# Attention block on one core: two heads per step, batched value products, row maxima from high parts

## What was changed

A step now holds two heads (a pair) with 512 queries each, where it held one head with 1024 queries; the score products keep their number and sizes. The value products of four steps are issued together, every fourth step, from five buffers of `prob` where there were two. The product for the row maxima takes the high parts alone: a head's 64 rows, on the lower row half for the even head and on the upper half for the odd one, and the two products of a pair stand next to each other in the order of work. The denominators are made as rows by a product of 64 columns of ones with the sums; ScalarE copies them to `den`, VectorE takes reciprocals in four chunks and one multiplication from PSUM into `o_cat`. The transposes, the trip of the reciprocals through DRAM, the copies out of `pv` and GpSimd's multiplication are gone. VectorE works through the jobs in their listed order, where it had an order of its own.

```diff
-STEPS = NH * TT
-LAG = 2
+NG = NPAIR * NHALF
+STEPS = NG * TT
+BATCHED = 4
+NPROB = 5
+NCHUNK = 4
...
-NO_BANK = ("statistics", "scale", "normalize")
+NO_BANK = ("statistics", "scale", "normalize", "reciprocal", "divide")
...
-            job0, job1 = ("max", h, qt, 0), ("max", h, qt, 1)
+    def maxima(g, steps):
+
...
+        for j, s in enumerate(steps):
+            both = [("max", g, j, 0), ("max", g, j, 1)]
             if s in second:
-                behind[s] = [job0, *behind[s][:1], job1, *behind[s][1:]]
+                behind[s] = both + behind[s]
                 continue
-            ahead[s].append(job0)
-            behind[s].insert(len(behind[s]) if s + 1 in second else 0, job1)
+            ahead[s] += both
...
+    for g in range(2, NG):
+        at = TT * (g - 1) - 2
+        maxima(g, range(at, at + TT))
+        behind[at + TT].append(("max_row", g))
...
-    for h in range(NH - 1):
-
-        at = 8 * h + 10
+    for g in range(NG - 1):
+
+        at = TT * g + 10
         behind[at] = ahead[at] + behind[at]
-        ahead[at] = [("denominator", h)]
-        behind[at + 1].append(("reciprocal_row", h))
+        ahead[at] = [("denominator", g)]
+        for c in range(NCHUNK):
+            behind[at + 1 + c].append(("reciprocal", g, c))
+        behind[at + NCHUNK].append(("divide", g))
...
-        def with_maxima(job, h, qt, before=()):
-
-            first, second = [[("max", h, qt, i)] for i in range(NHALF)]
-            if job[0] == "out" and job[1] > 0:
-                return whole(job, first, [], second)
-            return whole(job, list(before), first, second)
-
-        tail += whole(("v", 0)) + with_maxima(("v", 1), 0, 5) + [("denominator", NH - 1)]
-        tail += with_maxima(("v", 2), 0, 6) + with_maxima(("v", 3), 0, 7, [("reciprocal_row", NH - 1)])
+        def with_maxima(job, g, j):
+
+            return whole(job, [], [("max", g, j, e) for e in range(2)])
+
...
+        tail += [("reciprocal", last, c) for c in range(2, NCHUNK)] + [("divide", last)]
...
-        prob = sb("prob", [P, 2, L])
+        prob = sb("prob", [P, NPROB, L])
         key_sum = sb("key_sum", [P, 2, L])
-        recip = sb("recip", [P, TT])
-        recip_t = sb("recip_t", [TT, P])
-        side = sb("side", [P, L])
+        den = sb("den", [P, HALF])
...
+
+            pair, rest = divmod(s, NHALF * TT)
+            return pair, rest // TT, rest % TT, s // TT
+
+        def slot_of(pair, e):
+            return 2 * (pair % (NSLOT // 2)) + e
...
-                    mm = pe.matmul(bank, q_twin[:, h % NSLOT, tile(qt)], k_stack[:, h % NSLOT, half(i)],
+                        count = 16 if late else 16 * (QK_ITEMS - 1 + NHALF)
+                        pe.wait_ge(s_second_hi[late], (image_of(body, job) * NPAIR + (pair + 1)) * count)
+                    slot, qt, i = slot_of(pair, e), late * (TT // 2) + j // NHALF, j % NHALF
+                    rows = slice(D * e, D * e + D)
+                    mm = pe.matmul(bank, q_twin[rows, slot, tile(qt)], k_stack[rows, slot, half(i)],
                                    start=True, stop=True)
...
                 elif kind == "denominator":
 
...
-                    for qt in range(TT):
-                        mm = pe.matmul(bank[:, qt:qt + 1], key_sum[:, h % 2, tile(qt)], ones[:, 0:1],
+                    g = job[1]
+                    pe.wait_ge(s_sum, body.b * (NG * NSUM) + NSUM * (g + 1))
+                    for e in range(2):
+                        mm = pe.matmul(bank[D * e:D * e + D, :], ones[:, :], key_sum[:, g % 2, half(e)],
                                        start=True, stop=True)
-                elif kind == "reciprocal_row":
-
-
-                    pe.wait_ge(s_o, body.b * NH + (job[1] + 1))
-                    made = ("denominator", job[1])
-                    if body.bank(made) != body.bank(job):
-                        pe.wait_ge(s_taken[body.bank(made)], body.done(made))
-                    mm = pe.transpose(bank[0:TT, 0:P], recip[:, :], ident[:, :])
...
-                h, kt = s // TT, s % TT
-                slot = h % NSLOT
+                pair, i, kt, g = at_step(s)
...
-                for i in range(NHALF):
-                    pe.matmul(scores[:, s % 2, half(i)], k_stack[:, slot, tile(kt)], q_twin[:, slot, half(i)],
+                for e in range(2):
+                    slot = slot_of(pair, e)
+                    pe.matmul(scores[:, s % 2, half(e)], k_stack[:, slot, tile(kt)], q_twin[:, slot, half(i)],
                               start=True, stop=False)
-                for i in range(NHALF):
-                    mm = pe.matmul(scores[:, s % 2, half(i)], k_aug[:, slot, tile(kt)], q_aug[:, slot, half(i)],
+                for e in range(2):
+                    slot = slot_of(pair, e)
+                    mm = pe.matmul(scores[:, s % 2, half(e)], k_aug[:, slot, tile(kt)], q_aug[:, slot, half(i)],
                                    start=False, stop=True)
...
-            def step_pv(b, s):
-                h, kt = s // TT, s % TT
-                if kt == 0 and h > 1:
-                    pe.wait_ge(s_o, b * NH + h - 1)
-                v = v_all[:, kt, D * h:D * h + D]
-                pe.wait_ge(s_exp, b * STEPS + (s + 1))
-                for i in range(NHALF):
-                    mm = pe.matmul(pv[D * i:D * i + D, h % 2, :], v, prob[:, s % 2, half(i)],
-                                   start=(kt == 0), stop=(kt == TT - 1))
-                mm.then_inc(s_pv, 1)
+            def steps_pv(b, first_step):
+                for s in range(first_step, first_step + BATCHED):
+                    pair, _, kt, g = at_step(s)
+                    if kt == 0 and g > 1:
+                        pe.wait_ge(s_o, b * NG + g - 1)
+                    pe.wait_ge(s_exp, b * STEPS + (s + 1))
+                    for e in range(2):
+                        mm = pe.matmul(pv[D * e:D * e + D, g % 2, :], v_all[:, kt, pair * P + D * e:pair * P + D * e + D],
+                                       prob[:, s % NPROB, half(e)], start=(kt == 0), stop=(kt == TT - 1))
+                    mm.then_inc(s_pv, 1)
...
-                            step_pv(body.b, s - LAG + last_pv.index(n))
+                        steps_pv(body.b, s - BATCHED)
+                    for job in ahead:
                         do(body, job)
-                    if LAG <= s < STEPS:
-                        step_pv(body.b, s - LAG)
+                    if 0 < s < STEPS and s % BATCHED == 0:
+                        steps_pv(body.b, s - BATCHED)
                     for job in behind:
...
+                if kind == "denominator":
+                    g = job[1]
+                    if g > 0:
+                        act.wait_ge(s_o, body.b * NG + g)
+                    act.activation(den[:, :], bank, ACT.Copy).then_inc(taken, 1)
...
-                if s >= 2:
-                    h, kt = (s - 2) // TT, (s - 2) % TT
-                    act.wait_ge(s_pv, b * STEPS + (s - 1))
-                    act.wait_ge(s_sum, b * (NH * NSUM) + NSUM * h + max(kt, 1))
-                act.activation(prob[:, s % 2, :], scores[:, s % 2, :], ACT.Exp, scale=SCALE).then_inc(s_exp, 1)
+                if s >= NPROB:
+                    g, kt = (s - NPROB) // TT, (s - NPROB) % TT
+                    act.wait_ge(s_pv, b * STEPS + (s - NPROB + 1))
+                    act.wait_ge(s_sum, b * (NG * NSUM) + NSUM * g + max(kt, 1))
+                act.activation(prob[:, s % NPROB, :], scores[:, s % 2, :], ACT.Exp, scale=SCALE).then_inc(s_exp, 1)
...
+                    _, g, j, e = job
...
+                    col, i = e * (TT // 2) + j // NHALF, j % NHALF
+                    dve.tensor_reduce(mx[:, col, i:i + 1], bank, AX_X, ALU.max).then_inc(taken, 1)
+                    if j == TT - 1 and e == 1:
...
-                if kind == "denominator":
-                    dve.reciprocal(recip[:, :], bank[:, 0:TT]).then_inc(taken, 1)
+                if kind == "reciprocal":
+                    _, g, c = job
+                    if c == 0:
+                        made = ("denominator", g)
+                        dve.wait_ge(s_taken[body.bank(made)], body.done(made))
+                    dve.reciprocal(den[:, tile(c)], den[:, tile(c)]).then_inc(s_recip, 1)
+                if kind == "divide":
+                    g = job[1]
+                    pair, i = divmod(g, NHALF)
+                    dve.wait_ge(s_pv, body.b * STEPS + TT * (g + 1))
+                    dve.wait_ge(s_recip, body.b * (NG * NCHUNK) + NCHUNK * (g + 1))
+                    dve.tensor_tensor(o_cat[:, pair, half(i)], pv[:, g % 2, :], den[:, :], ALU.mult).then_inc(s_o, 1)
...
-            def take_o(b, h):
-                rows = slice(D * (h % 2), D * (h % 2) + D)
-                dve.wait_ge(s_pv, b * STEPS + TT * (h + 1))
-                dve.tensor_copy(o_cat[rows, h // 2, half(0)], pv[0:D, h % 2, :])
-                dve.tensor_copy(o_cat[rows, h // 2, half(1)], pv[D:P, h % 2, :]).then_inc(s_o, 1)
...
-                late = []
```

(172 more changed lines are left out.)

47 lines of the change are left out of this document (15 added, 32 removed).

## The program it belongs to

```python
g = (g - mean) * jax.lax.rsqrt(var + EPS)           # 32 groups
qkv = group_norm(xf, gamma, beta) @ w_qkv + b_qkv
q, k, v = (heads(q) * factor, heads(k) * factor, heads(v))
scores = jnp.einsum('bhqd,bhkd->bhqk', q, k)
attn = jax.nn.softmax(scores, axis=-1)
out = jnp.einsum('bhqk,bhkd->bhqd', attn, v)
h = out @ w_out + b_out
return (xf + h).reshape(B, H, W, C)
```

## The kernel as it stood

| what | value |
|---|---|
| median time | 5219.84 us |
| time of the profiled execution | 5233.11 us |
| its span | 5231.4 us |
| PE busy | 5026.2 us (96%) |
| DVE busy | 2347.8 us (45%) |
| ACT busy | 1641.9 us (31%) |
| POOL busy | 2603.2 us (50%) |
| mean granted TensorE clock | 0.971 |

### Its profile

How to read it: one execution, slowest core, us unless ns; L and a number is a source line. 1 busy time by engine, 2 the same in 40 slices (tenths; PEclk the granted TensorE clock), 3 DMA queues, 4 the chain that set the end, 5 groups by cost and what they waited for, 6 DMA issues and landing times. The chain is left out here.

```text
span 5231.4 us, 55554 instructions
## 1 busy us (share of the span) xinstructions
PE 5026.2 (96%) x17224; PEld 2382.3 (46%) x17224; DVE 2347.8 (45%) x3560; ACT 1641.9 (31%) x2081; POOL 2603.2 (50%) x1178
## 2 busy tenths in 40 slices
PE   6999999999999999999999999999999999999998
PEld 2444444444444444444444444444444444444444
DVE  3443534445344453444534445354453534435353
ACT  1332323323233232323323233232332323323232
POOL 0554535546355453554535455454553535545355
PEclk8999999999999999999999999999999999999998
DMA  2111111111111111111111111111111111111111
GB/s 62 28 41 45 33 55 25 41 49 32 55 29 39 43 33 53 33 41 37 35 54 35 47 29 37 49 37 50 26 35 51 35 53 25 41 45 33 51 27 43
DMA packets 111308, 211.07 MB, mean 40 GB/s; under 512 B 17664, under 2 KB 19712, under 8 KB 110976
## 3 DMA queue, kind: packets, MB, share of 16 engines
q1 hardware_dynamic: 110976, 206.90, 14.5%
HBM read 105.13 MB, written 34.08 MB: 27 GB/s over the span
## 5 line engine op out<-in xcount | busy, mean ns | idle before, releaser
L871 POOL TENSOR_TENSOR key_sum<-key_sum,prob 128x1024 f32<-128x1024 f32 x768 | 1822.2, 2373 | 1300.6 <-ACT prob L682 1299.6
L767 DVE TENSOR_REDUCE mx<-spare 128x1 f32<-128x512 f32 x2048 | 1402.4, 690 | 1963.6 <-PE spare L554 1956.0
L682 ACT ACTIVATE prob<-scores 128x1024 f32<-128x1024 f32 x1024 | 1047.1, 1024 | 2079.2 <-PE pv L599 1979.4
L599 PE MATMUL pv<-prob,v_all 128*64 128x512 f32 x4096 | 1134.0, 633 | 14.7 <-ACT prob L682 14.7
L554 PE MATMUL spare<-k_stack,q_twin 128*128 128x512 f32 x2048 | 1072.7, 530 | 53.3 <-ACT recip_t L674 22.6
L497 PE MATMUL spare<-xn,wqkv 128*128 128x512 f32 x2048 | 1032.5, 616 | 7.4 <-ACT xn L646 4.5
L554 PEld LDWEIGHTS spare<-k_stack,q_twin 128*128 128x128 f32 x2048 | 389.7, 193 | 1066.7 <-issue 582.9
L585 PE MATMUL scores<-q_twin,k_stack 128*128 128x512 f32 x2048 | 798.4, 472 | 0.2 <-DMA q_aug<-neg_max 0.2
L588 PE MATMUL scores<-q_aug,k_aug 65*128 65x512 f32 x2048 | 659.0, 403 | 0.0
L868 POOL TENSOR_TENSOR key_sum<-prob 128x1024 f32<-128x1024 f32 x128 | 301.8, 2358 | 708.3 <-ACT prob L682 698.7
L497 PEld LDWEIGHTS spare<-xn,wqkv 128*128 128x128 f32 x2048 | 368.6, 191 | 427.7 <-issue 324.9
(11 more groups left out here) (56 smaller groups left out, 2023.8 us busy)
## 6 DMA issues: line engine op xcount, KB each, us to landing
xt<-in_x SPq DMA_DIRECT2D x128, 256.0 KB, 2.7
k_aug<-k_stack SPq DMA_DIRECT2D x128, 256.0 KB, 3.1
q_twin<-q_twin SPq DMA_DIRECT2D x128, 256.0 KB, 3.0
side<-recip_dram SPq DMA_DIRECT2D x128, 256.0 KB, 3.5
prob<-in_x SPq DMA_DIRECT2D x128, 256.0 KB, 2.7
out<-prob SPq DMA_DIRECT2D x128, 256.0 KB, 2.0
wqkv<-in_w_qkv SPq DMA_DIRECT2D x4, 768.0 KB, 7.4
q_aug<-neg_max SPq DMA_DIRECT2D x128, 4.0 KB
```

Source lines behind the costliest of these rows:

```text
L599: mm = pe.matmul(pv[D * i:D * i + D, h % 2, :], v, prob[:, s % 2, half(i)], start=(kt == 0), stop=(kt == TT - 1))
L682: act.activation(prob[:, s % 2, :], scores[:, s % 2, :], ACT.Exp, scale=SCALE).then_inc(s_exp, 1)
L767: dve.tensor_reduce(mx[:, qt, i:i + 1], bank, AX_X, ALU.max).then_inc(taken, 1)
L871: pool.tensor_tensor(total, total, prob[:, s % 2, :], ALU.add).then_inc(s_sum, 1)
```

## Timing with the edit

The edit cost 23.2% of the run time.

The changed kernel takes 6437.4 us (median of 4 runs, 6414.22 to 6447.76), against 5221.65 us (4 runs) for the kernel before: 1.232 times as long, 95% interval 1.229 to 1.236. It is 1216 us slower. The prediction's sum gives 440 us slower, and the 5620 us that it states are 400 above the kernel before; it does not say where the 40 us between them went.

What follows compares the result with a forecast made beforehand. The prediction took TensorE, busy through almost the whole attention loop, to bound the kernel. A gain of about 470 us against a loss of about 910 gave net +440; it stated 5620 us, 8 in 10 between 5080 and 6050.

Steps and rivals of the forecast that it cites:

- The prediction's sum: Whole kernel: a loss of about 910 us from new waits against a gain of about 470 us from shorter work, net +440.
- These waits: TensorE's new waits for banks: 370 us behind projections, 290 us where a projection holds one bank, 250 us estimated; about 910.
- Behind a projection: Both maxima come after VectorE's two subtractions, so the second product starts about 2.3 us late, ten times an image: 370 us.
- Where a projection holds one bank: Both maxima share the other bank; the second waits for a 0.69 us reduction, some 0.85 us, 21 times an image: 290 us.
- The last 250 us: Denominator copies, the shift row behind a shorter step and long reciprocals on VectorE: an estimated 250 us of loss.
- work 470 us shorter: TensorE's queue: 180 us from paired maxima, 100 from value products in fours, 190 from denominators and their transposes.
- the 180 us for maxima of two heads streaming together: Row-maxima products on the row halves save 0.34 us once a pair, in about 33 of 64 pairs an image: 180 us.

## Looking back

### Why the prediction was right in direction and wrong in size

The main cause: TensorE waits for VectorE to read and free the two banks that the maxima share. Its idle time rose from 205 to 1055 us, and another 459 us of its busy time were lost to the lower of its two clocks, part of it shown to follow from the waits. Three things open the waits: the two maxima of a pair stand together on one bank, VectorE serves its list in order, and the value products that covered a wait in each step now come only every fourth step. With those three things undone, and the half-row maxima, the head pairs, the denominators as rows and all 15560 TensorE instructions kept, the kernel took 5408.5 us instead of 6437.4: 1029 of the 1216 us. Idle time of TensorE was then 205 us again, and the clock loss 236 us, against 135 before and 594 after.

- **Right: slower, because VectorE's list order and the shared banks make TensorE wait.** These waits were forecast at 910 us; idle rose by 850. Behind a projection, where the second maximum waits for the reading of the first, 2.3 us ten times an image (370 us) were forecast. The trace has 48 waits of 2.38 us and 65 of 3.24, in which a 0.94 us reciprocal stands in the chain as well: 325 us. Where a projection holds one bank, 290 us were forecast at 0.85 us; the trace has 333 waits of 0.79 us, 264 us. The last 250 us were an estimate without a row; 261 us of the added idle remain for them, of which some are other waits for VectorE's reading, so that this hit is in part luck.
- **The failed step that weighs most: the clock, put at nothing.** The sum holds work and waits alone, as if TensorE kept its clock. Busy time lost to the lower clock rose from 135 to 594 us, by 459. Without these 459 us the kernel would have taken about 5980 us, inside the forecast range of 5080 to 6050.
- **The other failed step: work 470 us shorter.** The trace shows 103 us less work at full clock (4891 to 4788). The denominators' line fell from 242 to 139 us, and the 36 us of their transposes are gone, together 139 us less; 190 were forecast with the waits behind the transposes. Four value products together take 3.59 us instead of 4.04 (115 us over 256 groups, forecast 100); put back into single steps, they cost 80 us. But the 180 us for maxima of two heads streaming together did not come: by difference, the maxima and what stands beside them cost some 120 to 150 us more than before, an estimate. The products do overlap, as these timelines (start, duration) show, after and before:

```profile
3049.20 0.73 PE L578 MATMUL scores<-q_twin,k_stack 128*128 128x512 f32 x2
3049.77 0.63 PE L582 MATMUL scores<-q_aug,k_aug 65*128 65x512 f32 x2
3050.33 0.50 PE L555 MATMUL spare<-k_stack,q_twin 64*128 64x512 f32 x2
3050.76 0.73 PE L578 MATMUL scores<-q_twin,k_stack 128*128 128x512 f32 x2
```

```profile
2523.72 0.63 PE L585 MATMUL scores<-q_twin,k_stack 128*128 128x512 f32 x2
2524.19 0.63 PE L588 MATMUL scores<-q_aug,k_aug 65*128 65x512 f32 x2
...
2535.09 0.63 PE L588 MATMUL scores<-q_aug,k_aug 65*128 65x512 f32 x2
2535.57 0.40 PE L554 MATMUL spare<-k_stack,q_twin 128*128 128x512 f32 x1
2535.90 1.08 PE L599 MATMUL pv<-prob,v_all 128*64 128x512 f32 x4
```

  Two take 0.43 us, where one took 0.33. But the score products around them take 0.57 and 0.56 us instead of 0.47 and 0.48, so the step's scores and pair take 1.56 us against 1.61 (two maxima at 0.33). A product of 64 rows by itself takes 0.44 us (3000.24 to 3000.68), longer than one of 128 rows. 29 of 64 pairs an image have both products on one bank, and of the other 35 only 23 start within 0.2 us of each other. The Trainium skill, "TensorEngine Tiling (Array Packing)", section "Key Properties", says that tiles work independently and that a change of tiling mode drains TensorE; the trace is in line with both, with 0.43 us for the two and about 0.1 us more for a neighbour on either side, but no run here separates the change of mode from the 64-row shape.
- **What brings the clock down is shown in part.** With VectorE's order mended, cutting the reductions from 512 to 64 columns, with the same products on TensorE, took 585 us away: idle fell from 873 to 460 us and the clock loss from 364 to 222, so shorter waits alone give clock back. The waits are not all of it: with idle time back at that of the kernel before, the loss is still 101 us above it, which the new shapes or their order may cost. Nor does the sum of idle time set the loss. The kernel with order and places mended is idle for 455 us and loses 446 to the clock, the one with the short reductions is idle for 460 and loses 222; and in the kernel before, VectorE's list order alone raised idle from 205 to 349 us without more loss. Which waits bring the clock down stays open. The Trainium skill, "TensorE: Matmul & The Clock Gate", section "A second HAM failure mode: psum-queue depth-cycling", tells of short idle times between product groups, from cycling through banks, that make the clock swing between its levels; the changed kernel agrees, with a clock of 1.00, 0.50 and 1.00 again around the wait near 3025 us and a mean of 0.894 against 0.971, and the kernel before in list order does not, with 0.973.
- **The parts do not add.** The order mended alone gives 400 us (6037.1), the places alone 646 (5791.5), both 650 (5787.9); each takes away much of the same long waits. Value products back in every step give a further 379 us.
- **Left over** with all three undone are 175 us between the profiled spans: 101 of clock and 74 of work (4965 us at full clock against 4891), none of idle. Of the shorter work only the denominators are left there, and by difference the half-row maxima and what stands beside them cost more than that. VectorE's reciprocals are little of the idle time: with 7 of 8 left out in the kernel with order and places mended, idle fell from 455 to 423 us and the time by 185 us, 161 of them clock loss.

### What to carry to other kernels

Work that looks movable can be the cover of a wait: before products are gathered into larger groups, ask for each step what will stand between a write to a bank and the next need of that bank. An idle gap of TensorE can cost more than its length: here 850 us of added idle came with 459 us of added clock loss, while in another kernel 144 us of added idle came with none, so look at the granted clock behind the gaps. When a product is made smaller, time the step around it, since its neighbours can pay for the change of shape.

### What the runs showed of the hardware

- With nearly the same idle time of TensorE in all (455 and 460 us), two kernels lost 446 and 222 us to the clock.
- Products on half the rows, between products on all rows, made their neighbours about 0.1 us longer each (0.57 and 0.56 us against 0.47 and 0.48).
- Once down, the clock stayed at half for some 3 to 14 us at a time between 3000 and 3400 us of the changed kernel, though TensorE was busy through most of it.
- In the kernel before, the clock also fell at 3121 and 3220 us, where TensorE had just made the denominators in 16 products of one column each, with the last wait in the records 12 and 7 us earlier.
- The maximum of two columns of 8 values on VectorE took 1.21 us in the mean, and 0.65 before; why was not tested.
- A reciprocal of 128 columns takes 0.93 us on VectorE, one of 8 columns 0.21 us.
